# An equivariant message layer of a four-layer graph network: features turned by row blocks, edge-network layers in three split passes one pair further ahead, low parts subtracted by GpSimd

### Which function is being tuned?

```python
x = _layernorm(x + L0(x, edge_index));  x = _layernorm(x + L1(x, edge_index))
x = _layernorm(x + L2(x, edge_attr_4, edge_attr_8, edge_index)); x = _layernorm(x + L3(x, edge_index))

# L2, where the change is
x0, x1 = _lin_irreps(x0, x1, W_up0, W_up1)          # features of each node, 128 + 3*128
h = edge_feats                                       # 8 numbers of each edge
for W in (W_mlp1, W_mlp2, W_mlp3):
    h = SILU_2MOM * jax.nn.silu(h @ W / jnp.sqrt(jnp.float32(W.shape[0])))
tpw = h @ W_mlp4 / jnp.sqrt(jnp.float32(W_mlp4.shape[0]))
w1, w2, w3, w4 = jnp.split(tpw, 4, axis=-1)
s0 = x0[sender];  s1 = x1[sender]                    # gathered rows
p1 = w1 * s0 * y0;  p2 = (w2 * s0)[:, :, None] * y1[:, None, :]
p3 = w3[:, :, None] * s1 * y0[:, None, :];  p4 = w4 * jnp.einsum('eum,em->eu', s1, y1) / SQRT3
msg0 = jax.ops.segment_sum(jnp.concatenate([p1, p4], axis=-1), receiver, num_segments=num_nodes)
msg1 = jax.ops.segment_sum(jnp.concatenate([p2, p3], axis=1), receiver, num_segments=num_nodes)
o0, o1 = _lin_irreps(msg0, msg1, W_out0, W_out1)
```

### Which lines change?

Before the loop, node features are transposed and multiplied by W_up block by block, with all copies of transposed blocks on ScalarE and all scaling on VectorE, and the accumulator is cleared by ScalarE instead of GpSimd. Layers two and three of the edge network become three passes over split operands: ScalarE makes the high part (an added copy) and the low part is a subtraction, in the loop on GpSimd. In pair p the TensorE order is now: layer two of pair p + 1 ahead of scatter 0, layer three ahead of scatter 3, the transposition and layer one of pair p + 2 ahead of scatters 4 and 5. GpSimd's subtractions stand behind its gathers 3 (between layers two and three), 6 (the low part of the third layer's output) and 7 (between layers one and two). The loop over pairs is one turn shorter, with two pairs unrolled behind it.

```diff
-            hA = t2("hA", [P, UNIT])
-            hB = t2("hB", [P, UNIT])
+            wmB_s, wmC_s = ([t2(f"{n}{part}", [P, P], F32R) for part in ("_hi", "_lo")] for n in ("wmB", "wmC"))
+            hid = t2("hid", [P, UNIT])
+            hid_s = [t2(f"hid{part}", [P, UNIT], F32R) for part in ("_hi", "_lo")]
...
             mT4 = shared[:, 8 * N:9 * N]
             y2 = acc[:, 0:NB * D].rearrange("p (c d) -> p c d", c=NB)
 
...
-            STEPS, COPIES = 4, 5
-            STEP_AT = {0: 0, 1: 1, 2: 2, 3: 3}
+            STEPS, COPIES = 4, 7
+            NEXT_AT, SECOND_AT = {0: 2, 3: 3}, {4: 0, 5: 1}
+            s_lo = sem("s_lo")
...
+                        sp.sem_inc(s_gate, 1)
                         load_input(p, b)
                         sp.wait_ge(s_sc, (p - 2) * PT + PT + 2)
...
                     for c in range(NB):
-                        sp.wait_ge(s_upd if c % 2 else s_upc, c // 2 + 1)
+                        sp.wait_ge(s_upd, c + 1)
...
-                    def pair(p, turn, b):
+                    def low_hidden(p, step):
+
+                        pool.wait_ge(s_mc, p * COPIES + 2 * step + 1)
+                        pool.sem_inc(s_gate, 1)
+                        pool.tensor_tensor(hid_s[1][:, :], hid[:, :], hid_s[0][:, :].bitcast(F32), ALU.subtract).then_inc(s_lo, 1)
+
+                    def pair(p, turn, b, second=True):
 
                         for i in range(PT):
                             pool.wait_ge(s_msg, p * PT + i + 1)
-                            pool.sem_inc(s_gate_pool, 1)
+                            pool.sem_inc(s_gate, 1)
                             gather(turn, 1 - b, i)
-                            if i == 4:
+                            if i == 3:
+                                low_hidden(p + 1, 2)
+                            if i == 6:
                                 low_h3(p + 1, 1 - b)
+                            if second and i == 7:
+                                low_hidden(p + 2, 1)
 
                     pool.memset(wmA[:, :], 0.0).then_inc(s_lows, 1)
                     pool.memset(wmB[:, :], 0.0).then_inc(s_lows, 1)
@@ -1091,36 +1104,40 @@
                     pool.tensor_scalar(wmA_s[0][:, :], wmA[:, :], 1.0, 1.0, ALU.mult, ALU.mult).then_inc(s_lows, 1)
...
-                    pool.memset(acc[:, :], 0.0).then_inc(s_lows, 1)
-                    low_h3(0, 0)
+                    pool.tensor_scalar(wmB_s[0][:, :], wmB[:, :], 1.0, 1.0, ALU.mult, ALU.mult).then_inc(s_lows, 1)
+                    pool.tensor_scalar(wmC_s[0][:, :], wmC[:, :], 1.0, 1.0, ALU.mult, ALU.mult).then_inc(s_lows, 1)
+                    pool.wait_ge(s_lows, 7)
+                    pool.tensor_tensor(wmB_s[1][:, :], wmB[:, :], wmB_s[0][:, :].bitcast(F32), ALU.subtract).then_inc(s_lows, 1)
+                    pool.tensor_tensor(wmC_s[1][:, :], wmC[:, :], wmC_s[0][:, :].bitcast(F32), ALU.subtract).then_inc(s_lows, 1)
                     pool.wait_ge(s_xup, 16 * NB)
                     for i in range(PT):
                         gather(0, 0, i)
+                        if i == 2:
+                            low_h3(0, 0)
                     pair(0, 0, 0)
-                    with pool.Fori(0, PAIRS // 2 - 1) as j:
+                    with pool.Fori(0, PAIRS // 2 - 2) as j:
                         pair(j * 2 + 1, j + 1, 1)
                         pair(j * 2 + 2, j + 1, 0)
+                    pair(PAIRS - 3, PAIRS // 2 - 1, 1)
+                    pair(PAIRS - 2, PAIRS // 2 - 1, 0, second=False)
                     for i in range(PT):
                         pool.wait_ge(s_sg[i], 16 * PAIRS)
 
-                def turn_features(pe):
-
-                    for c in range(NB):
-                        pe.wait_ge(s_x2, c + 1)
-                        for m in range(4):
-                            part = xs[:, c, 0:MUL] if m == 0 else xs[:, c, MUL + m - 1:D:3]
-                            mm = pe.transpose(ps[m][:, c * P:(c + 1) * P], part, ident[:, :])
+                def turn_features(pe, c):
+
+                    pe.wait_ge(s_x2, c + 1)
+                    for m in range(4):
+                        part = xs[:, c, 0:MUL] if m == 0 else xs[:, c, MUL + m - 1:D:3]
+                        mm = pe.transpose(ps[c][:, m * P:(m + 1) * P], part, ident[:, :])
                     mm.then_inc(s_uT, 1)
 
-                def up_features(pe):
-
-                    pe.wait_ge(s_w2, 16 * 6)
-                    pe.wait_ge(s_uTc, 4)
-                    for c in range(NB):
-                        for m in range(4):
-                            mm = pe.matmul(ps[c][:, m * MUL:(m + 1) * MUL], uT[:, m, c * P:(c + 1) * P],
-                                           wup[:, min(m, 1), :], start=True, stop=True)
-                        mm.then_inc(s_up, 1)
+                def up_features(pe, c):
+
+                    pe.wait_ge(s_uTc, c + 1)
+                    for m in range(4):
+                        mm = pe.matmul(ps[c][:, m * MUL:(m + 1) * MUL], uT[:, m, c * P:(c + 1) * P],
+                                       wup[:, min(m, 1), :], start=True, stop=True)
+                    mm.then_inc(s_up, 1)
 
                 @block.tensor
                 def _(pe):
...
+                        elif step == 1:
+                            pe.wait_ge(s_mc, p * COPIES + 1)
+                            pe.sem_inc(s_gate_pe, 1)
+                            for n in range(2):
+                                mm = pe.matmul(ps[MLP_BANK][:, :], wmA_s[n][:, :], efT[:, :], start=(n == 0), stop=(n == 1))
                         else:
-                            pe.wait_ge(s_mc, p * COPIES + step)
+                            pe.wait_ge(s_lo, p * 2 + step - 1)
                             pe.sem_inc(s_gate_pe, 1)
-                            ws, t = (((wmA_s[0][:, :], wmA_s[1][:, :]), efT), ((wmB[:, :],), hA), ((wmC[:, :],), hB))[step - 1]
-                            for n, w in enumerate(ws):
-                                mm = pe.matmul(ps[MLP_BANK][:, :], w, t[:, :], start=(n == 0), stop=(n == len(ws) - 1))
+                            for n, (w, e) in enumerate(SPLIT_PASSES):
+                                mm = pe.matmul(ps[MLP_BANK][:, :], (wmB_s, wmC_s)[step - 2][w][:, :], hid_s[e][:, :],
+                                               start=(n == 0), stop=(n == len(SPLIT_PASSES) - 1))
                         mm.then_inc(s_m, 1)
...
-                                if more and j in STEP_AT:
-                                    edge_mlp(p + 1, turn, 1 - b, STEP_AT[j])
+                                if more and j in NEXT_AT:
+                                    edge_mlp(p + 1, turn, 1 - b, NEXT_AT[j])
+                                if second and j in SECOND_AT:
+                                    edge_mlp(p + 2, turn + 1 - b, b, SECOND_AT[j])
                                 scatter(p, j)
...
                     edge_mlp(0, 0, 0, 0)
                     edge_mlp(0, 0, 0, 1)
-                    turn_features(pe)
+                    pe.wait_ge(s_w2, 16 * 6)
+                    for c in range(NB):
+                        turn_features(pe, c)
+                        if c:
+                            up_features(pe, c - 1)
+                    up_features(pe, NB - 1)
+                    pe.wait_ge(s_lows, 9)
                     edge_mlp(0, 0, 0, 2)
-                    up_features(pe)
                     edge_mlp(0, 0, 0, 3)
+                    edge_mlp(1, 0, 1, 0)
+                    edge_mlp(1, 0, 1, 1)
                     pe.wait_ge(s_w4, 1)
-                    pe.wait_ge(s_upc, 2)
-                    pe.wait_ge(s_upd, 2)
+                    pe.wait_ge(s_upd, NB)
                     weights(0, 0, 0)
                     pair(0, 0, 0)
-                    with pe.Fori(0, PAIRS // 2 - 1) as j:
+                    with pe.Fori(0, PAIRS // 2 - 2) as j:
                         pair(j * 2 + 1, j + 1, 1)
                         pair(j * 2 + 2, j + 1, 0)
-                    pair(PAIRS - 1, 0, 1, more=False)
+                    pair(PAIRS - 3, PAIRS // 2 - 1, 1)
+                    pair(PAIRS - 2, PAIRS // 2 - 1, 0, second=False)
+                    pair(PAIRS - 1, 0, 1, more=False, second=False)
 
...
                         elif step < 3:
-                            act.activation((hA, hB)[step - 1][:, :], src_ps[:, :], ACT.Silu,
+                            act.activation(hid[:, :], src_ps[:, :], ACT.Silu,
                                            scale=(8 ** -0.5, SILU_2MOM * HID ** -0.5)[step - 1]).then_inc(s_mc, 1)
+                            act.wait_ge(s_mc, p * COPIES + 2 * step)
+                            act.activation(hid_s[0][:, :], hid[:, :], ACT.Copy).then_inc(s_mc, 1)
                         else:
                             if not isinstance(p, int) or p > 0:
...
-                            if more and i in STEP_AT:
-                                edge_mlp(p + 1, 1 - b, STEP_AT[i])
+                            if more and i in NEXT_AT:
```

(68 more changed lines are left out.)

### What did one profiled run look like?

The page is one execution under the profiler, slowest core; times in us unless marked ns, Lnnn a source line. Parts: engine busy times, 40 slices in busy tenths (PEclk is TensorE's granted clock), DMA queues, the critical chain, the costliest instruction groups (busy, mean ns, idle before and its releaser), DMA issues. The chain is left out here.

```text
span 1129.8 us, 23009 instructions
## 1 busy us (share of the span) xinstructions
PE 1058.3 (94%) x7181; PEld 755.0 (67%) x7181; DVE 688.5 (61%) x1674; ACT 454.4 (40%) x1173; POOL 428.8 (38%) x347
## 2 busy tenths in 40 slices
PE   4999988889999999999949999999999979999998
PEld 2444457768787887887836767776766846954883
DVE  8859979845215125124266888888888768613753
ACT  3010039833123023023034666666666526612650
POOL 5777777024172271280025654555565100000000
PEclk9999989989999999999967999999999989999999
DMA  8010000032032032020035676666555220000000
GB/s 283 10 46 9 10 10 8 1 112 75 1 112 74 0 111 74 37 74 0 1 85 167 177 189 168 173 179 161 151 163 156 49 75 1 1 1 0 2 1 37
DMA packets 66715, 84.28 MB, mean 75 GB/s; under 512 B 37937, under 2 KB 41073, under 8 KB 66418
## 3 DMA queue, kind: packets, MB, share of 16 engines
q1 hardware_dynamic: 51058, 44.43, 13.0%
q0 software_dynamic: 15616, 39.34, 12.6%
HBM read 78.29 MB, written 5.44 MB: 74 GB/s over the span
## 5 line engine op out<-in xcount | busy, mean ns | idle before, releaser
L1177 PEld LDWEIGHTS bank<-msg,ohy 128*64 128x64 f32 x1440 | 156.3, 138 | 53.0 <-issue 53.0
L1068 POOL DMA_INDIRECT shared<-xup_dram,rb x144 | 136.6, 948 | 127.1 <-DVE msg L1369 59.1
L1177 PE MATMUL bank<-msg,ohy 128*64 128x128 f32 x1440 | 182.1, 278 | 2.3 <-issue 2.0
L1180 PE MATMUL bank<-msg,ohy 128*64 128x128 f32 x1440 | 182.2, 278 | 0.0
L1271 ACT ACTIVATE ohy<-oh,rb 128x64 f32<-128x64 f32 x576 | 148.4, 335 | 27.0 <-DVE oh L1355 16.9
L1180 PEld LDWEIGHTS bank<-msg,ohy 128*64 128x64 f32 x1440 | 156.3, 138 | 0.0
L294 POOL DMA_INDIRECT records<-rec,pos_i x128 | 136.6, 1067 | 40.8 <-issue 39.7
L1369 DVE TENSOR_TENSOR msg<-bank,shared 128x768 f32<-128x768 f32 x144 | 135.6, 941 | 0.0
L336 PE MATMUL bank<-ohs,ohd 128*128 128x512 bf16 x512 | 112.4, 382 | 3.3 <-DVE ohs L529 3.2
L336 PEld LDWEIGHTS bank<-ohs,ohd 128*128 128x128 bf16 x512 | 50.3, 99 | 65.6 <-DVE ohs L529 4.8
L172 POOL TENSOR_SCALAR wA_hi<-stage 128x2048 fp32r<-128x2048 f32 x7 | 13.4, 1916 | 167.1 <-PE bank L736 167.1
(11 more groups left out here) (280 smaller groups left out, 2214.5 us busy)
## 6 DMA issues: line engine op xcount, KB each, us to landing
w_sb<-in_L_gnn_W_dram SPq DMA_DIRECT2D x12, 512.0 KB
stage<-in_L_gnn_Wq_dram SPq DMA_DIRECT2D x4, 1024.0 KB, 5.2
stage<-in_L_gnn_Wk_dram SPq DMA_DIRECT2D x4, 1024.0 KB, 7.2
stage<-in_L_gnn_Wv_dram SPq DMA_DIRECT2D x4, 1024.0 KB, 5.0
stage<-in_L_gnn_Wskip_dram SPq DMA_DIRECT2D x4, 1024.0 KB, 5.1
stage<-in_L_gnn_Wlin_dram SPq DMA_DIRECT2D x4, 1024.0 KB, 5.4
shared<-xup_dram,rb POOLq DMA_INDIRECT x144, 3.6
records<-rec,pos_i POOLq DMA_INDIRECT x128
```

The costliest lines, as they stand in the source:

```text
L1068: pool.indirect_dma_start(sg[:, i, :], None, xup_dram.ap()[:, :], bass.IndirectOffsetOnAxis(ap=rb[:, b, i, R_SRC:R_SRC + 1].bitcast(I32), ...
L1177: pe.matmul(bank[0:GW, col * MUL:(col + 1) * MUL], rows[:, y, :], m[:, blk, :], start=(k == 0 and n in (0, 4)), stop=(k == FT - 1 and n >= ...
L1180: mm = pe.matmul(bank[GW:P, col * MUL:(col + 1) * MUL], rows[:, y, :], m[:, blk, :], start=(k == 0 and n == 0), stop=(k == FT - 1 and n == ...
```

### What were the times without the change?

| | before |
|---|---|
| median of 3 runs | 1134.01 us (1130.25 to 1134.08) |
| profiled execution | 1131.65 us, span 1129.8 us, mean granted TensorE clock 0.974 |
| PE busy, whole span | 1058.3 us, 94% |
| DVE / ACT / POOL busy, whole span | 688.5 / 454.4 / 428.8 us |
| 564 to 597 us (head of the third layer) | PE 14.43, DVE 21.36, ACT 12.57, POOL 10.56 us busy, granted clock 0.69 |
| 700 to 750 us (loop of pairs) | PE 50.00, DVE 41.74, ACT 32.60, POOL 26.64 us busy, granted clock 1.00 |

### What was expected?

The prediction took gapless TensorE to bound the loop; 17 waits of 4.4 us for GpSimd's late subtraction, 75 us, less 7 us saved, gave +68 us and 1200 us, 80% range 1184 to 1214 us.

### Faster or slower?

The edit cost 10.7% of the run time.

| | before | after |
|---|---|---|
| median | 1134.01 us (1130.25 to 1134.08) | 1253.9 us (1253.33 to 1257.56) |
| ratio | | 1.1074, 95% interval 1.1051 to 1.1097 |
| span of the profiled execution, mean granted clock | 1129.8 us, 0.974 | 1252.2 us, 0.934 |
| from one load of records to the next, loop | 16.56 us | 23.79 us |

The kernel became slower by 120 us. The forecast had the side right and the size wrong: 1200 us, with 1184 to 1214 us as its range.

What follows compares the result with a forecast made beforehand.

Steps and rivals of the forecast that it cites:

- That TensorE sets the end of the loop: Loop of pairs: TensorE has no gap, 50.00 of 50 us busy, and a pair takes 16.54 us.
- what the split layers save: Layers two and three on TensorE: 0.34 us a pair, 17 times, 6 us; about 1 us more for steps moved ahead.
- The wait ahead of layer three: TensorE arrives at 705.7, GpSimd's subtraction behind four gathers ends at 710.2: a wait of 4.4 us in each of 17 pairs.
- the delay is not caught up: Loop: the request of the next records hangs on the last scatter, so the full 75 us of waiting counts.
- 17 x 4.4 = 75 us: Loop: TensorE's waiting ahead of layer three, summed over 17 pairs; with 7 us saved this is +68 us.
- The second wait: Loop: the low part of the output behind gather 6 may add some tenths of a us a pair.
- The head: Ahead of the loop: VectorE undisturbed during clearing may gain, first weights wait behind three gathers; taken as zero.
- The rivals: Follow-up experiments: added work costs the time wherever it stands (above 1230 us), or split products lower the clock; no chances given.

### Why the prediction had the side right and the size wrong

**The main cause.** The changed kernel takes 1253.9 us instead of 1134.01 because the subtraction that gives TensorE the low part for layer three of the edge network stands behind four gathers in GpSimd's program. The first of those gathers cannot start before the next records have landed. TensorE therefore stands for 4.2 us in each pair (66.9 us in 16 waits), and the work behind each wait runs for a while at half the clock (granted clock 0.50 from 750.3 to about 756 us in the pair looked at). With that one subtraction moved ahead of the gathers the kernel took 1171.38 us. With all three of a pair's subtractions moved to where TensorE finds them done, the same instructions took 1133.27 us, as the kernel before.

**That TensorE sets the end of the loop, and what the split layers save: right in kind, half the size.** The prediction counted on 0.34 us a pair from three passes in place of one f32 product in both layers, and on 7 us in all with the steps moved ahead of the loop. With the subtractions in time most pairs took 16.2 us instead of 16.5, but the mean was 16.41, and the whole layer was 3.6 us shorter, with waits of 3.2 us in all left in its loop.

**The wait ahead of layer three: right.** The prediction read it from the kernel before: first gather at the landing of the records, 1.25 us for each gather, 1.3 us for the subtraction, against TensorE's own work up to layer three. It said 4.4 us, 17 times; the trace shows 4.2 us in the mean, and 69.8 us in the 17 pairs where it said 75. (It charged 5.0 us for four gathers. Three steps of 1.25 us and the last gather's own 0.95 make 4.7, which gives a wait of 4.1 us.) That the delay is not caught up, because the next load of records hangs on the last scatter, was right too: every pair is longer. In the pair looked at, TensorE's last scatter product before the wait ends at 746.4 and layer three starts at 750.30.

**What the sum took the work behind the wait to cost: wrong, the largest miss.** The step "17 x 4.4 = 75 us" charged the waiting alone and let everything else run at the durations of a TensorE without gaps. In the kernel before the granted clock of the loop was 1.00. In the changed kernel it is 0.85, and behind each wait a 512-column pass takes 0.63 us instead of 0.39, with the next one starting 0.43 us behind it instead of 0.23: 1.2 GHz instead of 2.4. With the wait filled by products that nobody reads, the clock was 1.00, the interval between two pairs fell from 23.8 to 21.6 us in the mean and the time from 1253.9 to 1218.07 us. So the missing term is 2.2 us a pair, about 36 us in all, and the forecast of 1200 us had nothing for it. The Trainium skill, in "TensorE: Matmul & The Clock Gate", section "What's actually happening", says that the gate sets the clock "based on how busy the PE has been recently". By that rule the trace agrees: the lower level appears behind the 3.9 us wait, and with the wait filled it does not.

**The second wait: named, but its size was left out.** The prediction said "some tenths a pair" for the output's low part behind gather 6 and put nothing in the sum. The trace shows 1.0 us a pair, 17.6 us in 17 waits. The chain was there to be added up: once layer three is late, weights for tile 6, message 6, gather 6 and then the subtraction follow each other, and TensorE has 1.0 us less work than they take.

**The head: taken as zero, and about zero.** The stretch from the layer's start to the first load of the loop, which holds the head and the first pair, took 51.9 us in the kernel before and 58.2 in the changed one. With all subtractions of the loop in their earlier places, and the head as changed, it took 51.1 us. So the 6.3 us are not the head's. They are the first pair's share of the same trouble: it too waits 3.0 and 1.0 us for the two low parts. Within the head, gains and losses cancel. VectorE gets 4 us back, as its `ln_std` no longer takes 4.17 us beside GpSimd's clearing of the accumulator. TensorE waits for weights from DRAM until 579.12, and its first weights products start 33.0 us after the layer's start instead of 27.0, with two steps of the network for the next pair now ahead of them. The wait that the prediction named, for the subtraction behind three gathers, is 0.75 us of this. That zero came out is in part luck, since none of these terms was worked out. A kernel with only the head changed was not run.

**The sum.** 69.8 us of waiting ahead of layer three, 17.6 us ahead of the weights and about 36 us for the clock, less the 3.6 us that the layer gains with its subtractions in time, make 120 us. From its start to the transpositions behind the loop the layer grew by 121.9 us (330.2 to 452.0).

**The rivals.** That the added copies, subtractions and split products are the cost is refuted by the reordered kernel at 1133.27 us. That the split products lower the clock is refuted twice: by that kernel's clock of 1.00, and by the kernel before with one idle subtraction behind gather 4 and layer three waiting for its end. That one has plain f32 layers, waits 4.0 us a pair, shows a clock of 0.86 and took 1236.01 us.

### What carries over to other kernels?

When a change puts an operand's last step onto an engine with a queue of its own, write down when that engine gets to it in its program order, from the event that releases the first item of its queue, and compare it with when the reader arrives; an engine that is half idle (GpSimd was busy for 26.6 of 50 us in the kernel before) can still be late. If the difference is a wait of some us on a TensorE that had no gaps, add what the clock takes behind it: here 4.2 us of waiting cost about 6.4 us. And after adding up one wait, go once more round the loop with the reader delayed, since the next hand-over may then be late too.

### What did the runs show of the hardware?

- Waits of about 4 us, one in each pair of 23 to 24 us, took the granted clock of the loop from 1.00 to between 0.84 and 0.90. The price behind such a wait was 2.1 to 2.3 us.
- Waits of 1.7 us, one in 18 us, left the clock at 1.00 in the windows from 650 to 800 us, in the run with only the low part of layer three made earlier. But two later pairs of that run with the same wait had a clock of 0.91 and took 1.7 us longer: behind a wait of 1.75 us that ended at 837.1 the clock was 0.53 from 838 to 840 us. A short wait is thus not safe; why it was harmless in most pairs stays open.
- A bare semaphore increment of GpSimd, written behind a gather, released TensorE before that gather began (layer three at 707.25, the gather at 708.55), while an increment on the end of a subtraction in the same place held it for 4.0 us (the kernel before took 1136.86 us with the first and 1236.01 us with the second). The Trainium skill, in "Advanced Engine Details and Errata", section "Sequencer Loop", describes engine instructions that are pushed into a queue while control instructions are executed by the sequencer itself. That fits these two runs, which differ in that subtraction and in what carries the increment.
- With GpSimd clearing a 128x5120 tile (574.08 to 578.43), a VectorE instruction on 4 elements a partition took 4.17 us; with the clearing on ScalarE, where it had ended 2.7 us earlier, the same instruction took 0.17 us. The Trainium skill, in "GPSIMD Engine Reference", section "1. Specifications", lists GpSimd's SBUF interfaces as shared with VectorE, with contention for some forms of VectorE's instructions. The trace agrees with that as far as one instruction can show it; whether this one was of such a form, the trace does not say.
